# The fp32r residues of the cross-attention's output projection on GpSimd instead of VectorE

**Profile.** How to read it: one execution, slowest core, us unless ns; L and a number is a source line. 1 busy time by engine, 2 the same in 40 slices (tenths; PEclk the granted TensorE clock), 3 DMA queues, 4 the chain that set the end, 5 groups by cost and what they waited for, 6 DMA issues and landing times.

```text
span 1485.0 us, 20034 instructions
## 1 busy us (share of the span) xinstructions
PE 1342.8 (90%) x6891; PEld 779.3 (52%) x6891; DVE 1012.5 (68%) x1602; ACT 783.7 (53%) x1035; POOL 690.7 (47%) x345
## 2 busy tenths in 40 slices
PE   8989889888888888888999769999998989999996
PEld 6767433333333333336777645444442468888885
DVE  7666776777777778736575767788886685544343
ACT  4221455666666666655576365677775423232331
POOL 4333465676776757651121125566664736601011
PEclk9999988999999999999999887999999999999998
DMA  7464222223222222133554656779873337010100
GB/s 273 170 241 135 73 58 60 80 80 85 68 81 71 59 72 60 51 134 118 188 213 159 171 168 164 183 209 264 234 204 118 121 128 291 1 57 1 58 29 29
DMA packets 95277, 184.08 MB, mean 124 GB/s; under 512 B 15300, under 2 KB 17732, under 8 KB 94664
## 3 DMA queue, kind: packets, MB, share of 16 engines
q1 hardware_dynamic: 95176, 182.77, 39.1%
HBM read 113.24 MB, written 68.42 MB: 122 GB/s over the span
## 4 chain that ended last, share of the span: by engine, by line
PE 37%; issue 29%; DVE 13%; POOL 11%; ACT 6%; DMA 3%; SPq 0%; POOLq 0%; ACTq 0%; DVEq 0%
PE self_ps_o L1688 8%; PE self_ps_s L1640 6%; DVE self_neg_max L2098 6%; PE self_ps_t L91 5%; PE self_ps_s L91 4%; POOL cross_partial L841 4%; PE self_ps_t L1663 3%; PE self_ps_t L1673 2%; ACT self_probs L1856 2%; PE self_ps_t L1677 2%; PE self_ps_o L549 1%; POOL cross_out L848 1%; PE self_ps_o L91 1%; PE self_ps_s L520 1%; PE self_ps_t L1766 1%
## 5 line engine op out<-in xcount | busy, mean ns | idle before, releaser
L2098 DVE TENSOR_REDUCE self_neg_max<-self_ps_s 128x1 f32<-128x512 f32 x512 | 322.6, 682 | 117.5 <-PE self_ps_s L1640 117.5
L1856 ACT ACTIVATE self_probs<-self_ps_t 128x1024 f32<-128x1024 f32 x256 | 248.6, 1022 | 114.2 <-PE self_ps_t L1663 111.3
L2000 POOL TENSOR_TENSOR self_partial<-self_probs 128x1024 f32<-128x1024 f32 x64 | 156.8, 2469 | 160.4 <-ACT self_probs L1856 160.4
L1640 PE MATMUL self_ps_s<-self_k_stack,self_q_stack 48*128 48x512 f32 x512 | 176.7, 448 | 38.0 <-DVE self_neg_max L2098 31.0
L911 DVE TENSOR_REDUCE cross_minima<-self_ps_s 128x32 f32<-128x512 f32 x256 | 162.4, 680 | 23.5 <-PE self_ps_s L520 18.4
L1688 PE MATMUL self_ps_o<-self_probs,self_v 128*32 128x512 f32 x1024 | 143.4, 633 | 24.2 <-DVE self_first L2128 12.5
L2000 POOL TENSOR_TENSOR self_partial<-self_partial,self_probs 128x1024 f32<-128x1024 f32 x64 | 157.3, 2478 | 4.5 <-ACT self_probs L1856 3.3
L703 ACT ACTIVATE cross_probs<-self_ps_t 128x1024 f32<-128x1024 f32 x128 | 125.8, 1021 | 56.5 <-PE self_ps_t L543 54.9
L1640 PEld LDWEIGHTS self_ps_s<-self_k_stack,self_q_stack 48*128 48x128 f32 x512 | 77.8, 194 | 125.3 <-DVE self_neg_max L2098 114.6
L91 PE MATMUL self_ps_t<-f_y_hi,f_up_hi 128*128 128x512 f32 x352 | 137.4, 390 | 0.9 <-DVE f_y_lo L987 0.8
L91 PE MATMUL self_ps_t<-f_y_lo,f_up_hi 128*128 128x512 f32 x352 | 137.0, 389 | 0.0
(11 more groups left out here) (287 smaller groups left out, 2685.8 us busy)
## 6 DMA issues: line engine op xcount, KB each, us to landing
self_q_stack<-scratch_q SPq DMA_DIRECT2D x192, 64.0 KB, 2.2
self_k_stack<-scratch_k SPq DMA_DIRECT2D x192, 64.0 KB, 2.2
cross_q_stack<-scratch_cq SPq DMA_DIRECT2D x48, 256.0 KB, 4.9
cross_k_stack<-scratch_ck SPq DMA_DIRECT2D x48, 256.0 KB, 6.8
scratch_q<-parts SPq DMA_DIRECT2D x8, 1024.0 KB, 4.0
scratch_k<-parts SPq DMA_DIRECT2D x8, 1024.0 KB, 4.0
scratch_ck<-m_parts SPq DMA_DIRECT2D x16, 512.0 KB, 2.8
scratch_cq<-m_parts SPq DMA_DIRECT2D x16, 512.0 KB, 2.7
```

The costliest lines, as they stand in the source:

```text
L1640: pe.matmul(bank[:, :], q_stack[rows, h % SLOTS, pair, n * P:(n + 1) * P], k_stack[rows, h % SLOTS, pair, :], start=True, stop=True).then_ ...
L1856: act.activation(probs[:, st % PB, 2 * pair:2 * pair + 2, :], slot[:, :, :], ACT.Exp, scale=SCALE).then_inc(turn_read, 1)
L2000: pool.tensor_tensor(total, former if c == 1 else total, probs[:, st % PB, heads, :], ALU.add).then_inc(added, 1)
L2098: dve.tensor_reduce(neg_max[:, h % 2, col:col + 1], bank[:, :], AX_X, ALU.max, negate=True).then_inc(scores_read, 1)
```

**Starting point.**

- median of three runs: 1481.84 us (1474.11 to 1484.28)
- the profiled execution, own time: 1486.76 us
- its span: 1485.0 us
- mean granted TensorE clock: 0.962 of full speed
- TensorE matmuls busy: 1342.8 us, 90%
- VectorE busy: 1012.5 us, 68%
- ScalarE busy: 783.7 us, 53%
- GpSimd busy: 690.7 us, 47%
- the code of the change: about 1120 to 1232 us of the span

**Task.**

```python
ctx = _attn(qT, k.transpose(0, 2, 1, 3), v.transpose(0, 2, 1, 3))
...
ctx = ctx + DCA_WEIGHT * ctx_dca          # (4, 512, 512)
return ctx @ Wo + bo
...
x = _layernorm(x + _L0_xattn_ref(x, ctx_1024, ...))
x = _layernorm(x + _L0_ffn_ref(x, ...))
```

**Patch.** The two subtractions, `lower_wo` (4 of 128x512) and `lower_o` (16 of 128x512), go from VectorE's program to GpSimd's. For `Wo` and batches 0 to 2 they stand at the same steps of the plan; at a step where GpSimd also adds the bias to residual rows (`residual_bias`), they stand ahead of it. For the last batch they stand on GpSimd between the bias of batch 2 and that of batch 3; on VectorE they stood at the twelfth row tile.

```diff
     def gpsimd(pool):
+        def lower_wo(k):
+            pool.wait_ge(*wo_hi_done.at(k + 1))
+            pool.tensor_tensor(wo_lo[:, k, :], wo_raw[:, k, :], wo_hi[:, k, :].bitcast(F32), ALU.subtract
+                               ).then_inc(wo_lo_done.sem, 1)
+
+        def lower_o(batch, k):
+            pool.wait_ge(*o_hi_done.at(EC * batch + k + 1))
+            pool.tensor_tensor(o_lo[batch][:, k, :], o_raw[batch][:, k, :], o_hi[batch][:, k, :].bitcast(F32),
+                               ALU.subtract).then_inc(o_lo_done.sem, 1)
...
             elif key[0] == "step":
+                for k in SPLIT_AT.get(key[1] - TT * (NH - 3), ()):
+                    lower_wo(k)
+                for batch in range(B - 1):
+                    for k in SPLIT_AT.get(key[1] - TT * (NH - 2 + batch), ()):
+                        lower_o(batch, k)
                 if STEPS - TT <= key[1] < STEPS:
                     residual_bias(0, key[1] - STEPS + TT)
...
-        for batch in range(2, B):
-            for n in range(TT):
-                residual_bias(batch, n)
+        for n in range(TT):
+            residual_bias(2, n)
+        for k in range(EC):
+            lower_o(B - 1, k)
+        for n in range(TT):
+            residual_bias(B - 1, n)
...
     def vector(dve):
-        def lower_wo(k): ...
-        def lower_o(batch, k): ...
...
-                for k in SPLIT_AT.get(key[1] - TT * (NH - 3), ()):
-                    lower_wo(k)
-                for batch in range(B - 1):
-                    for k in SPLIT_AT.get(key[1] - TT * (NH - 2 + batch), ()):
-                        lower_o(batch, k)
...
-                if i == 11:
-                    for k in range(EC):
-                        lower_o(B - 1, k)
```

More of the change, by code:

```diff
@@ L940, in quotient @@
                               ).then_inc(output_read.sem, 1)
[L942 to L950, removed]
         def peak_up(n):
```

**Forecast.** TensorE was taken to bound the kernel where the change acts, with 13.4 us of waits, plus a little clock, to recover. 5.8 + 3.1 - 1.0 = 7.9 us less, 1481.8 to 1474 us, range 1465 to 1483.

**Effect.** Run time went down by 0.51%.

| | before | after |
|---|---|---|
| median | 1478.28 us (15 runs) | 1471.65 us (15 runs) |
| ratio after to before | | 0.9949, 95% interval 0.9929 to 0.9970 |
| the profiled execution, own time | 1486.76 us | 1471.30 us |
| its span | 1485.0 us | 1469.5 us |
| VectorE busy | 1012.5 us | 990.5 us |

By the ratio the kernel is 0.5% faster, about 7.5 us of 1478. The two spans differ by 15.5 us, which is more than the change made: GpSimd's first addition of partial sums in the third-last head group, where nothing is changed yet, already comes 6.86 us earlier (1119.44 and 1112.58 us). So all that follows is measured inside one stage, from that addition to the first matmul of the feed-forward network. It took 105.93 us before and 97.85 us after, 8.08 us less.

The account below looks back on a forecast made before the run.

Parts of the forecast that it names:

- The weights, 5.8 us: Before the last maxima: four weight subtractions leave VectorE's path and fit GpSimd's idle time as about 5.2 us; 5.8 us off.
- The tiles of the third batch, 3.1 us: Before 1200 us: batch 2's tiles wait for VectorE's last two lower parts, 3.14 us; on GpSimd they needn't queue; 3.1 off.
- The charge of 1.0 us for GpSimd's queue: Ahead of the last group's additions: 2.24 us idle for 5.2 us work, additions and first projections up to 3 us later.
- The way to the other side, 1486 us: GpSimd becomes the queue everything waits for, making 20 parts at over 1.29 us; kernel takes about 1486 us.
- the gain before the exponentials: Gain before 1143 us, which the 1486 us case has lost in the wait for exponentials.
- a delay at each batch: In the 1486 us case, the 3 us delay of GpSimd's additions returns at each of batches 0 to 2.

**Why the prediction was right in the sum and wrong in its parts.**

The main cause of the measured gain is that TensorE no longer waits for the lower parts of the last two batches, which VectorE made behind its residuals and normalisations: before, two waits of 3.01 and 1.31 us for those of the third batch, with a granted clock of 0.53 behind them, from 1197 to 1204 us; after, no wait in that part is longer than 0.80 us. With those eight subtractions alone on GpSimd, the stage from the third-last head group's additions to the network took 99.46 us instead of 105.93, at a ratio of 0.9966; with all twenty it took 97.85 us, at 0.9949.

The forecast was 7.9 us less, and about 7.5 us were measured. Its sum, 5.8 + 3.1 - 1.0, hit by luck, through errors that cancelled: by the parts of the stage, the change gave nothing for the weights, 6.68 us at the end, 1.55 us that the forecast hadn't seen, and a loss of 0.15 us where 1.0 had been charged.

- **The weights, 5.8 us: wrong, they gave nothing.** The step that failed is that the weights' subtractions, 5.8 us of VectorE and "all of it on that path", would leave the path because they "fit into its idle time" on GpSimd. The order and the idle time were read rightly. But 0.26 us after GpSimd began the four, VectorE came to the copy from which the last row maxima of the scores are made, and that copy, 0.17 us before, took 4.68 us and ended with GpSimd's last subtraction. The path had exchanged 5.8 us of work for 4.7 us of being locked out, and TensorE turned (transposed) the maxima 16.3 us into the stage in either kernel. With the weights' subtractions alone on GpSimd the ratio was 0.9996 (0.9975 to 1.0017). With the whole change, and GpSimd waiting until the maxima were made, the copy took 0.18 us, the stage 92.07 instead of 97.85 us, and the ratio to the kernel before was 0.9898. The maxima then came 4.52 us earlier. So 4.5 of the 5.8 us were there to be had, and about 1.4 more by the clock, but not by moving the work alone. The hint stood in the trace of the kernel before: of the 5.8 us on VectorE, 3.94 were a single subtraction that ran beside two of GpSimd's additions and ended 0.56 us after the second, where the usual one took 0.68.
- **The tiles of the third batch, 3.1 us: the mechanism was right, the size too small.** The forecast took 3.1 us as the duration of the batch's last two subtractions, which it saw end just before the matmuls went on. That reading was off: TensorE waited 3.01 us for the first of the batch's lower parts, which came behind a normalisation of 5.70 us, and 1.31 us for the third, and went on before the last was made. The part of the stage behind the last value product fell by 6.68 us, from 37.61 to 30.93. Of this, 3.92 us were waiting time (4.85 to 0.93 us without matmuls). The other 2.76 us were the same matmuls at a granted clock of 1.00 instead of 0.91; the forecast had left the clock out of the sum. It also spoke of the third batch alone. With only that batch's subtractions moved, TensorE waited 4.12 us for the fourth batch's instead and the ratio was 0.9989; with both batches' moved it was 0.9966.
- **Additions without a neighbour, 1.55 us: not in the sum.** The gain was in the first part of the stage, up to the first projection. While VectorE made the first batch's lower parts, GpSimd's last two additions of partial sums and the addition of two quotients between them took 2.84, 1.73 and 2.79 us. Without them they took 2.39, 1.27 and 2.37, 1.33 us less, and TensorE's wait for the sums fell from 1.70 to 0.34 us. With the weights alone moved this part kept its length (38.16 us); with the inputs alone moved it had the gain (36.52).
- **The charge of 1.0 us for GpSimd's queue: 0.15.** Counted from the first projection, GpSimd's additions for the last head group came 2.2 us later (5.52 us behind it instead of 3.27), but the part of the stage in which they lie took 30.42 instead of 30.27 us, since TensorE had other matmuls.
- **The way to the other side, 1486 us.** It had GpSimd as the queue that everything waits for, with the gain before the exponentials lost and a delay at each batch. That gain was lost, though not in a wait for exponentials. The delays did not come.

The 15.5 us between the two profiled spans would have misled: 6.9 of them lie ahead of the first changed instruction.

**What to carry to other kernels.**

Work that goes from VectorE to GpSimd leaves VectorE's queue, but not always VectorE's time: look at what VectorE runs in the same microseconds, above all the short operation on the path, and put the moved work behind it; one wait of 1 us on GpSimd was worth 5.8 us here. An operation that takes several times its usual time beside the other engine's (0.68 to 3.94 us here) is a sign that the two exclude each other, and moving it to the other side may only change who waits. Where the moved work feeds successive batches, move it for all that come due behind the same queue, since moving it for one lets TensorE run into the next one's wait.

**What the runs showed of the hardware.**

- VectorE's copy, subtraction and normalisation, all from SBUF to SBUF, and GpSimd's tensor operations kept each other out. The copy of 128x16 took 0.17 us alone and 4.68 us beside four GpSimd subtractions; the normalisation of 128x512 took 0.54 us alone and 1.51 beside such subtractions; GpSimd's addition of 128x1024 took 2.39 us alone and 2.84 beside VectorE's subtractions. Not all of VectorE's operations were kept out: its reductions of scores from PSUM kept their 0.68 us a piece beside GpSimd's additions, and the statistics of the layer norm, also from SBUF to SBUF, their 0.70 us beside GpSimd's biases. The Trainium skill, in "SBUF — State Buffer", section "Who interferes with whom", calls this an exclusive lock of a port pair that the two engines share, held for a whole instruction, in which issue order decides who blocks. The trace agrees: the copy waited when it came second and took 0.18 us when it came first. Here it waited for four GpSimd instructions in a row and not for one; why the lock did not pass to it between them, no run shows.
- The granted clock fell after TensorE had waited. Behind its wait of 4.12 us with only the third batch moved, the clock was 0.50, the lower of the two levels (1.2 and 2.4 GHz), and a projection matmul took 0.63 us instead of 0.39. Of the three parts of the stage in the kernel before, the two with waits of 3.00 and 2.71 us and of 3.01 and 1.31 us had a mean clock of 0.91, and the one without a wait had 1.00; so had the last part after the change, where the longest wait was 0.80 us. In this stage, 2.8 us of the 8.1 were gained that way.
